# Five places for result tiles, single reads of the first row's last pieces, and two reorderings in attention

## The edit

There are four parts. The result tiles get five places instead of three, two of which lie in the wide block's x (`xst[1]`), whose content is not needed while results are evicted; ScalarE waits for stores before it writes that x again. In the first expert stage the first row's fourth w1/w3 piece and both w2 pieces are no longer loaded early but read once, at their own indices; their issues come straight behind the routing, and the second expert stage's w2 pieces too. In attention, GpSimd adds the rows of three blocks ahead of everything else and those of the others one step at a time, and computes `mgain` in step 4. VectorE takes the gate's top two at the begin of a step instead of its end. (Two stages also share four semaphores now.)

```diff
+EARLY13 = (3, 4)
+EARLY2 = (0, 2)
...
+def transfers(early, nth, r, k):
+    return 2 + (r == 0 and k < early[nth])
...
+def place_y(y):
+    return (0, 1, 2, 3, 4, 0)[y % 6]
+
+def puts_before(y):
+    return 2 * (y // 6) + y % 6 // 5 if place_y(y) == 0 else y // 6
...
-        self.yst = [vf32(179200 + 4096 * i, D) for i in range(3)]
+        self.yst = [vf32(at, D) for at in (179200, 183296, 187392, 151552, 155648)]
...
# route_vector
+    e13, e2 = EARLY13[nth], EARLY2[nth]
...
+    if e13 < P13:
+        v.wait_ge(r.ready13, 1)
+        v.scalar_tensor_tensor(m.idx13[:, e13:P13], cur[:, 0:1].broadcast_to((128, P13 - e13)),
+                               float(P13 * 128), m.row13[:, e13:P13], ALU.mult,
+                               ALU.add).then_inc(r.ready13, 1)
+    if e2 < P2:
...
# route_gpsimd
-    g.wait_ge(r.ready13, 1)
-
-    def first13(k):
-        g.wait_ge(m.s_w13[place13(nth, 0, k)], loaded13(nth, 0, -1, k))
+    g.wait_ge(r.ready13, 1 + (EARLY13[nth] < P13))
+    for k in range(P13):
+        if k < EARLY13[nth]:
+            g.wait_ge(m.s_w13[place13(nth, 0, k)], loaded13(nth, 0, -1, k))
         piece13(g, m, nth, 0, 0, k).then_inc(m.s_w13[place13(nth, 0, k)], 16)
-
-    for k in range(P13 - 1):
-        first13(k)
-    if nth == 0:
-        early13(g, m, 0, P13 - 1).then_inc(m.s_w13[place13(0, 0, P13 - 1)], 16)
     for n, st in enumerate(tiles_of(0, 1)):
         gather(g, m, 2 + n, st).then_inc(m.s_xg[2 + n], 16)
-    if nth == 0:
-        for k in range(P2):
-            early2(g, m, 0, k).then_inc(m.s_w2[place2(0, 0, k)], 16)
-    first13(P13 - 1)
+    g.wait_ge(r.ready2, 1 + (EARLY2[nth] < P2))
+    for k in range(P2):
+        if k < EARLY2[nth]:
+            g.wait_ge(m.s_w2[place2(nth, 0, k)], loaded2(nth, 0, -1, k))
+        piece2(g, m, nth, 0, 0, k).then_inc(m.s_w2[place2(nth, 0, k)], 16)
...
# ffn, gpsimd_program
-        g.wait_ge(m.route[nth].ready2, 1)
-        for k in range(P2):
-            g.wait_ge(m.s_w2[place2(nth, 0, k)], loaded2(nth, 0, -1, k))
-            next2(0, k)
...
# ffn, scalar_program, keep
+            if g % 2 == 1 and g > 1 and n == 0:
+                for z in (y - 3, y - 4):
+                    a.wait_ge(m.s_put[place_y(z)], 16 * (puts_before(z) + 1))
...
# ffn, evictions (ScalarE; VectorE the same)
-                    if y >= 3:
-                        a.wait_ge(m.s_put[y % 3], 16 * (y // 3))
-                    a.activation(m.yst[y % 3][:, 0:512], ps[4 + 2 * (y % 2)], AF.Copy,
+                    if puts_before(y) > 0:
+                        a.wait_ge(m.s_put[place_y(y)], 16 * puts_before(y))
+                    a.activation(m.yst[place_y(y)][:, 0:512], ps[4 + 2 * (y % 2)], AF.Copy,
                                  scale=m.cs[:, st:st + 1]).then_inc(m.s_ya, 1)
...
# attention, gpsimd_program
+        for b in range(3):
+            add_rows(b, 0)
+            if b > 0:
+                add_rows(b - 1, 1)
         g.memset(m.wqt, 0.0).then_inc(s_wz, 1)
...
-        for b in range(NX1 + 1):
-            if b < NX1:
-                add_rows(b, 0)
-            if b > 0:
-                add_rows(b - 1, 1)
-        g.wait_ge(s_gain, 16)
-        g.tensor_scalar(m.mgain, m.gain, m.scal[:, 2:3], None, ALU.mult).then_inc(s_mg, 1)
-        g.wait_ge(s_mg, 1)
-        g.wait_ge(s_bias, 16)
         for s in range(steps):
...
-            if NX1 <= s + 3 < NT:
+            if s + 3 < NT:
                 add_rows(s + 3, 0)
-            if NX1 <= s + 2 < NT:
+            if s + 2 < NT:
                 add_rows(s + 2, 1)
+            if s == 4:
+                g.wait_ge(s_gain, 16)
+                g.tensor_scalar(m.mgain, m.gain, m.scal[:, 2:3], None, ALU.mult).then_inc(s_mg, 1)
...
# attention, vector_program: moved from the end of a step to here, ahead of bn_stats
+            a = s - 10
+            if 0 <= a < NT:
+                b = ORDER[a]
+                n = turn["gate", a, 0]
+                v.wait_ge(s_tev, n + 1)
+                v.max(m.top[:, b * 8:b * 8 + 8], m.att[:, 24:32]).then_inc(s_gtop, 1)
+                v.engine_nop()
+                v.wait_ge(s_gtop, a + 1)
+                v.max_index(m.itop[:, b * 8:b * 8 + 8], m.top[:, b * 8:b * 8 + 8],
+                            m.att[:, 24:32]).then_inc(s_gitop, 1)
```

More of the change, by code:

```diff
@@ L64, in place2, with loads_before @@
     return (P2 * r + k) % RING2
-def loads_before(place, per, nth, r, k):
+def transfers(early, nth, r, k):
+    return 2 + (r == 0 and k < early[nth])
+def loads_before(place, early, per, nth, r, k):
     at = place(nth, r, k)
-    return sum(3 if rr == 0 else 2 for n in range(nth + 1) for rr in range(r if n == nth else NR)
-               for kk in range(per) if place(n, rr, kk) == at)
+    return sum(transfers(early, n, rr, kk) for n in range(nth + 1)
+               for rr in range(r if n == nth else NR) for kk in range(per) if place(n, rr, kk) == at)
 def loaded13(nth, r, ab, k):
-    return 16 * (loads_before(place13, P13, nth, r, k) + ab + (2 if r == 0 else 1))
+    return 16 * (loads_before(place13, EARLY13, P13, nth, r, k) + ab
+                 + transfers(EARLY13, nth, r, k) - 1)
 def loaded2(nth, r, ab, k):
-    return 16 * (loads_before(place2, P2, nth, r, k) + ab + (2 if r == 0 else 1))
+    return 16 * (loads_before(place2, EARLY2, P2, nth, r, k) + ab + transfers(EARLY2, nth, r, k) - 1)
+def place_y(y):
+    return (0, 1, 2, 3, 4, 0)[y % 6]
+def puts_before(y):
+    return 2 * (y // 6) + y % 6 // 5 if place_y(y) == 0 else y // 6
 def sems(nc, es, stage, names):
@@ L211, in __init__ @@
         self.s_row = ring(nc, es, "row", NT)
-        self.s_put = ring(nc, es, "put", 3)
+        self.s_put = ring(nc, es, "put", 5)
         self.s_out = ring(nc, es, "out", NX1)
@@ L216, in __init__ @@
         self.route = [RouteSems(nc, es, name) for name in ("ra", "rb")]
+        self.s_ln = sems(nc, es, "norm", "st mv ln rs")
         self.s_xz, self.s_pz = sems(nc, es, "pro", "xz pz")
@@ L536, in route_vector @@
                     ALU.add).then_inc(r.ready2, 1)
+    if e13 < P13:
[4 more added lines that the diff above has]
+    if e2 < P2:
+        v.wait_ge(r.ready2, 1)
+        v.scalar_tensor_tensor(m.idx2[:, e2:P2], cur[:, 0:1].broadcast_to((128, P2 - e2)),
+                               float(P2 * 128), m.row13[:, e2:P2], ALU.mult,
+                               ALU.add).then_inc(r.ready2, 1)
     width = m.width.rearrange("p (k j) -> p k j", j=8)
@@ L597, in first_stage @@
     s_sc, s_sca, s_mix = sems(nc, es, "pro", "sc sca mix")
-    s_st, s_mv, s_ln, s_rs, s_norm, s_tr, s_tev, s_gate, s_top, s_itop = sems(
-        nc, es, "in", "st mv ln rs norm tr tev gate top itop")
+    s_norm, s_tr, s_tev, s_gate, s_top, s_itop = sems(nc, es, "in", "norm tr tev gate top itop")
+    s_st, s_mv, s_ln, s_rs = m.s_ln
     r = m.route[0]
@@ L659, in gpsimd_program @@
         g.wait_ge(s_x[11], 16)
-        for k in range(P13 - 1):
+        for k in range(EARLY13[0]):
             early13(g, m, 0, k).then_inc(m.s_w13[place13(0, 0, k)], 16)
@@ L809, in result @@
                 for z in range(y0 - tiles(ab + 1), y0):
-                    g.wait_ge(m.s_put[z % 3], 16 * (z // 3 + 1))
+                    g.wait_ge(m.s_put[place_y(z)], 16 * (puts_before(z) + 1))
             g.wait_ge(m.s_ya, y + 1)
             g.wait_ge(m.s_yd, y + 1)
-            put(g, m, nth, y % 3, tiles_of(r, ab)[n]).then_inc(m.s_put[y % 3], 16)
+            put(g, m, nth, place_y(y), tiles_of(r, ab)[n]).then_inc(m.s_put[place_y(y)], 16)
         def after(block, chunks):
@@ L881, in gpsimd_program @@
                 result(r, 1, n)
-        for y in range(first_tile(first + 2 * NR) - 4, first_tile(first + 2 * NR)):
-            g.wait_ge(m.s_put[y % 3], 16 * (y // 3 + 1))
+        for y in range(first_tile(first + 2 * NR) - 5, first_tile(first + 2 * NR)):
+            g.wait_ge(m.s_put[place_y(y)], 16 * (puts_before(y) + 1))
     def tensor_program(t):
@@ L1020, in vector_program @@
                     v.wait_ge(m.s_yp, y + 1)
-                    if y >= 3:
-                        v.wait_ge(m.s_put[y % 3], 16 * (y // 3))
-                    v.tensor_scalar(m.yst[y % 3][:, 512:1024], ps[5 + 2 * (y % 2)],
+                    if puts_before(y) > 0:
+                        v.wait_ge(m.s_put[place_y(y)], 16 * puts_before(y))
+                    v.tensor_scalar(m.yst[place_y(y)][:, 512:1024], ps[5 + 2 * (y % 2)],
                                     m.cs[:, st:st + 1], None, ALU.mult).then_inc(m.s_yd, 1)
@@ L1036, in attention @@
     s_gain, s_bias, s_mg, s_wq, s_wk, s_wz = sems(nc, es, "at", "gain bias mg wq wk wz")
-    s_st, s_mv, s_ln, s_rs, s_n2, s_tw, s_tev = sems(nc, es, "at", "st mv ln rs n2 tw tev")
+    s_n2, s_tw, s_tev = sems(nc, es, "at", "n2 tw tev")
+    s_st, s_mv, s_ln, s_rs = m.s_ln
     s_sim, s_sime, s_top, s_thr, s_pen, s_sc, s_max, s_exp, s_one = sems(
@@ L1073, in sync_program @@
         sync.wait_ge(m.s_yp, first_tile(2 * NR))
-        sync.wait_ge(m.s_put[2], 16 * (first_tile(2 * NR) // 3))
```

(20 more changed lines are left out.)

## What the kernel has to compute

```python
x = x + 0.5 * ffn(layernorm(x))
x = x + attn(layernorm(x))
x = x + 0.5 * ffn(layernorm(x))

def ffn(x):                       # 8 experts, D = 1024, F = 2048
    weights, idx = top_k(softmax(x @ gate_w.T), 2)
    weights /= weights.sum(-1)
    # of each token's two experts e:
    out_e = (silu(x @ w1[e].T) * (x @ w3[e].T)) @ w2[e].T
    return sum(weights * out)

def attn(x):
    sim = x @ x.T / sqrt(D)       # strictly causal
    A = the 8 largest of each row
    score = where(A, (x @ Wq.T) @ (x @ Wk.T).T / sqrt(32), -1e9)
    blended = mix * x + (1 - mix) * softmax(score) @ x
    return gelu(blended * gain + bias) * scale
```

## Baseline

| what | value |
|---|---|
| median of 3 runs | 2026.54 us |
| profiled execution, its own time | 2018.72 us |
| its span (core 1, the slowest) | 2017.0 us |
| spans of the 8 cores | 1975.7 to 2017.0 us |
| TensorE matmul busy | 1728.2 us (86%) |
| VectorE, ScalarE, GpSimd busy | 34%, 30%, 27% |
| share of the chain that ended last | PE 72%, VectorE 11%, DMA 9% |
| attention's first memset on GpSimd (line 1102) begins | 878.23 us |

### Its profile

The page is one execution under the profiler, slowest core; times in us unless marked ns, Lnnn a source line. Parts: engine busy times, 40 slices in busy tenths (PEclk is TensorE's granted clock), DMA queues, the critical chain, the costliest instruction groups (busy, mean ns, idle before and its releaser), DMA issues.

```text
span 2017.0 us, 32975 instructions; the slowest of 8 cores (1975.7 to 2017.0 us)
## 1 busy us (share of the span) xinstructions
PE 1728.2 (86%) x13850; PEld 1246.7 (62%) x13882; DVE 678.5 (34%) x1374; ACT 600.7 (30%) x1049; POOL 551.9 (27%) x494
## 2 busy tenths in 40 slices
PE   3369999999999998934778833999999999998997
PEld 3256777676777776713444412767776777776775
DVE  8612121222222221214987665222222222221222
ACT  4012222222222232213666530222222323222222
POOL 2222222221222221123433242222323223222321
PEclk9989999999999999967999865999999999999999
DMA  9999898988979798068451395889898989999941
GB/s 256 162 167 180 147 176 155 184 141 175 164 161 178 166 185 205 22 142 168 119 143 48 84 180 104 143 139 176 156 174 160 175 153 183 156 184 154 190 72 27
DMA packets 80708, 305.43 MB, mean 151 GB/s; under 512 B 30636, under 2 KB 30636, under 8 KB 69808
## 3 DMA queue, kind: packets, MB, share of 16 engines
q0 software_dynamic: 68464, 268.71, 74.2%
q1 hardware_dynamic: 12096, 34.61, 4.9%
HBM read 915.70 MB, written 67.11 MB: 487 GB/s over the span
## 4 chain that ended last, share of the span: by engine, by line
PE 72%; DVE 11%; DMA 9%; issue 2%; ACT 2%; POOL 2%; another core or an unknown queue 1%; SPq 0%; ACTq 0%; DVEq 0%; POOLq 0%
PE psc L964 24%; PE ps L929 22%; PE ps L936 21%; DMA arena<-yrows 3%; DMA y<-arena,sidx 2%; PE psc L905 2%; PE ps L1417 2%; DMA arena<-w,idx 1%; DVE arena L1187 1%; DMA yrows<-arena,sidx 1%; DVE att L1225 1%; DVE arena L1172 1%; DMA arena<-w 1%; DVE arena L447 1%
## 5 line engine op out<-in xcount | busy, mean ns | idle before, releaser
L929 PE MATMUL ps<-arena 128*128 128x0 bf16 x4096 | 539.4, 275 | 61.1 <-DVE arena L1016 31.9
L936 PE MATMUL ps<-arena 128*128 128x0 bf16 x4096 | 536.8, 274 | 0.0
L964 PE MATMUL psc<-arena 128*128 128x0 bf16 x3072 | 535.5, 336 | 0.3 <-issue 0.3
L1016 DVE TENSOR_TENSOR arena<-ps,arena 128x512 bf16<-128x512 f32 (+1 forms) x512 | 284.6, 558 | 708.6 <-PE ps L936 657.8
L929 PEld LDWEIGHTS ps<-arena 128*128 128x128 bf16 x4096 | 394.5, 99 | 122.9 <-DVE arena L1016 35.9
L936 PEld LDWEIGHTS ps<-arena 128*128 128x128 bf16 x4096 | 401.2, 99 | 52.5
L964 PEld LDWEIGHTS psc<-arena 128*128 128x128 bf16 x3072 | 259.6, 98 | 269.7 <-issue 1.3
L993 ACT ACTIVATE arena<-ps 128x512 bf16<-128x512 f32 (+1 forms) x512 | 249.2, 489 | 530.6 <-PE ps L929 493.7
L1023 DVE TENSOR_SCALAR arena<-psc,cs 128x512 f32<-128x512 f32 x96 | 72.1, 751 | 491.4 <-PE psc L964 454.3
L234 POOL DMA_INDIRECT arena<-w,idx x128 | 127.1, 993 | 403.0 <-PE ps L936 286.1
L1002 ACT ACTIVATE arena<-psc,cs 128x512 f32<-128x512 f32 x96 | 66.0, 687 | 529.0 <-PE psc L964 491.5
(11 more groups left out here) (242 smaller groups left out, 915.4 us busy)
## 6 DMA issues: line engine op xcount, KB each, us to landing
arena<-w POOLq DMA_DIRECT2D x12, 2048.0 KB
arena<-x SPq DMA_DIRECT2D x32, 512.0 KB, 11.4
arena<-yrows POOLq DMA_DIRECT2D x32, 512.0 KB, 8.4
xnrows<-arena SPq DMA_DIRECT2D x32, 256.0 KB, 13.1
y<-arena SPq DMA_DIRECT2D x16, 512.0 KB, 3.4
arena<-w,idx POOLq DMA_INDIRECT x192
arena<-xnrows,gidx POOLq DMA_INDIRECT x96
yrows<-arena,sidx POOLq DMA_INDIRECT x48
```

The costliest lines, as they stand in the source:

```text
L929: mm = t.matmul(pa[:, 0:cap].shape_from_register(shape(r, ab)), w[:, dc * 128:(dc + 1) * 128], x[:, dc * cap:(dc + 1) * cap].shape_from_re ...
L936: mm = t.matmul(pb[:, 0:cap].shape_from_register(shape(r, ab)), w[:, 1024 + dc * 128:1024 + (dc + 1) * 128], x[:, dc * cap:(dc + 1) * cap] ...
L964: mm = t.matmul(ps[4 + 2 * (y % 2) + half].shape_from_register(size), m.h[:, f * 512 + n * 128:f * 512 + (n + 1) * 128], m.w2[place2(nth, ...
L1016: v.tensor_tensor(m.h[:, c * 512:c * 512 + N], ps[2 * (n % 2) + 1][:, 0:N], m.sil[n % 3][:, 0:N], ALU.mult).then_inc(m.s_h, 1)
```

## Forecast, written ahead of the run

TensorE was taken to bound the expert stages, a chain through VectorE, GpSimd and ScalarE attention. Gains 15 + 20 + 17 + 9 = 61 us, less 5 for weight transfers, took 2026.5 to 1970 us, range 1946 to 1997.

## Measured

Faster: a run takes 3.6% less time than it did.

The changed kernel takes 1951.41 us (median of 4 runs, 1947.74 to 1963.28), the kernel before 2026.54 us beside it: the ratio is 0.9639, with a 95% interval of 0.9585 to 0.9692. The profiled execution took 1953.93 us against 2018.72 us. Some executions ran in a slower state of the chip, with a lower granted clock on one die or both; they are left out of all ratios and medians here, and for the kernel with the adds in one go that leaves two executions, of 1957.68 and 1984.91 us, and no ratio.

The account below looks back on a forecast made before the run.

Parts of the forecast that it names:

- Places: Expert stages: with five result places no eviction waits for a store inside a wide block; 20 us gained.
- Start of the first expert stage: The first row's fourth piece, read once, lands before TensorE asks; nearly all 15 us of waiting go.
- 5 us off for weights in general: Deduction of 5 us for weight transfers needed sooner while the DMA engines are already 90% busy.
- Start of attention: GpSimd, adding step by step, reaches VectorE's first blend in time; 17 us gained together.
- the 13 us forecast: Attention's start: 10 us for GpSimd reaching the first blend in time, plus 3 for the gain product.
- The 4 us for what no longer stands ahead of the first add: Attention's start: memset and q/k issues no longer precede GpSimd's first add; about 4 us gained.
- Gate: Attention steps: ScalarE's gate copy, ahead of the Gelu, waits for VectorE's top two; 1 us in each of some nine steps.
- the last steps hang on GpSimd: Attention's late steps depend on GpSimd, which was taken as unchanged there; no gain was counted for them.
- ScalarE's new wait: Before writing the next wide x, about 15 us into the narrow block, ScalarE waits for stores; under 3 us cost.
- The strongest way to slower: Stores take 18 us in every row, ScalarE's wait stalls transposes, adds and weight loads collide; about 2040 us; slower: chance 0.02.

## Review

### Why the prediction was right, and which of its terms were not

**The main cause.** The forecast was 1970 us (1946 to 1997) and faster by over 2%; the kernel takes 1951.4 us, ratio 0.9639 to the kernel before. In a second comparison it takes 1943.6 us and the kernel before 2013.7 us, ratio 0.9654; the kernels with one part put back, told of here, were run in that one. Four gains make it, and the largest are the five places for result tiles: alone they bring the kernel from 2013.7 to 1983.7 us (ratio 0.9845), and without them the changed kernel takes 1981.9 instead of 1943.6 us. The gains are nearly independent: on the mean of the cores, the parts taken out one at a time cost 67 us together, and the whole change brings 64. The forecast had all four mechanisms. Two of its sizes were too small by half or nearly so (places, gate), and two were too large (start of the first stage, start of attention).

**Places: 20 us forecast, 30 to 38 measured.** The mechanism held. With three places, the fourth tile of a wide block is evicted only when the first tile's store has landed. It is best seen in row 6 of the first expert stage of the kernel before, core 6: first VectorE, then GpSimd, then TensorE.

```profile
763.75 0.75 DVE L1023 TENSOR_SCALAR arena<-psc,cs 128x512 f32<-128x512 f32 x1 [0.61 <-PE psc L964]
779.42 0.75 DVE L1023 TENSOR_SCALAR arena<-psc,cs 128x512 f32<-128x512 f32 x1 [14.92 <-DMA yrows<-arena,sidx]
```

```profile
757.02 1.01 POOL L260 DMA_INDIRECT yrows<-arena,sidx  x1 [10.44 <-DVE arena L1023]
...
780.93 0.96 POOL L260 DMA_INDIRECT yrows<-arena,sidx  x1 [14.70 <-DVE arena L1023]
782.19 1.03 POOL L242 DMA_INDIRECT arena<-w,idx  x1 [0.30 <-issue]
```

```profile
767.53 1.04 PE L936 MATMUL ps<-arena 128*128 128x0 bf16 x8
780.88 1.89 PE L929 MATMUL ps<-arena 128*128 128x0 bf16 x8 [12.32 <-DVE arena L1016]
```

The first tile's store, issued at 757.02, holds its place until the fourth tile's eviction starts at 779.42. TensorE gets two chunks further and then stands for 12.32 us, and GpSimd's next weight load waits until 782.19 as well. When TensorE goes on, its granted clock is 0.50 from 780.90 to 783.50 us, the lower of its two levels, 1.2 GHz, and eight matmuls take 1.89 us instead of 1.04. The Trainium skill ("TensorE: Matmul & The Clock Gate", Part 1, What's actually happening) says that the throttled state is the default and activity releases it; the trace agrees, with a granted clock of 0.78 and 0.88 in the two stretches of 20 us around the stall and 1.00 before and after them. Row 6 of that core went from 100.8 to 88.8 us with the change, no other part of which acts there.

What failed is the size. The forecast took 20 us from the waits of a single core, on which VectorE lost 20 us to stores of the second expert stage, and left a part of TensorE's 31.9 us of waiting behind VectorE to other causes. Almost all of it was this: on the same core 7.8 us are left with the places alone, 24 us less. Nor is one core enough: on core 6 VectorE waited 28.4 + 25.2 us for stores where the forecast's core had 8.7 + 19.8, and TensorE's wait behind VectorE runs from 9.1 us on core 4 to 36.2 us on core 3. The Trainium skill ("Perfetto Trace Analysis", Optimization Strategy) holds that a gap that keeps coming back on the engine that should be saturated can mean too few buffers; the trace agrees, since the gap recurred at the end of wide blocks and left with two more.

**Start of the first expert stage: 15 us forecast, 8 to 9 kept.** TensorE's 15.2 us for the fourth piece did go, and the first narrow block became 18.7 us shorter. But the forecast wrote nearly all of it down as gain and took only 5 us off for weights in general. With only the old loads of the first row put back, the changed kernel takes 1951.8 instead of 1943.6 us. The rest of the stage gave 9.9 us back (705.7 us with the old loads, 715.6 with the new ones), 7.4 of them in row 0: the w2 pieces are now asked for 18 us sooner than before, and they aren't there. On core 6 TensorE waits 4.9 us for them between 92 and 215 us, its granted clock is 0.66 from 130 to 140 us, in and behind the longest of these waits (4.3 us), and ScalarE's longest wait for a w2 tile in that stretch is 14.6 us instead of 7.4 before. The second read itself was empty here, so that the first row's expert is the one that was loaded early: the bytes moved are 305.43 MB with and without the three early loads of 2048 KB, and in the kernel before the indirect loads of that stretch land in 3.3 us and the direct ones in 31.1 us (median from issue). It cost its place in the queue, behind two w2 transfers.

**Start of attention: 17 us forecast, 10 to 13 measured.** GpSimd does come to the first blend in time and waits 7.20 us for it. The term assumed that the blend itself would be ready as early as before. It is not. On the mean of the cores, GpSimd takes the blend up 1.5 us after VectorE starts it and not 14.1, which is 12.6 of the 13 us forecast; but from the first statistics to the blend it took 34.2 us before and 37.2 after, and 34.0 with the adds back in one go, so 3 us are lost ahead of it. The statistics of the third block come 1.8 us later than before and those of the seventh 3.1 us; the q/k issues that now stand between the adds and the gain product that now runs beside VectorE (below) lie in that stretch, and no run separates them. The 4 us for what no longer stands ahead of the first add are there: 27.0 us to the first statistics with the adds in one go, 23.0 us with the change. In the first comparison that term was only 1.2 us, 25.1 against 23.9.

**Gate: 9 us forecast, 16 to 19 measured.** The forecast was that ScalarE's gate copy, and with it the Gelu behind it, waits for VectorE's top two in each step. With the top two back at the end of a step the kernel takes 1962.6 instead of 1943.6 us, and the stretch from the first to the last residual 231.9 instead of 215.3 us. VectorE waits for the Gelu 13 times and 32.6 us then, and 5 times and 17.2 us with the change. The mechanism is as forecast, the per-step size of 1 us is not. It was read from VectorE's 1.25 us of idle time in one step, and taken for nine. The steps' lengths (residual to residual, means over 8 cores) show that it grows with the block: 15.6 to 14.2 us in the fourth interval, 17.5 to 15.6 in the seventh, 20.6 to 17.7 in the eleventh. The top eight and the mask before the gate's top two grow with the width, the Gelu hung behind all of them, and with it VectorE's next residual. So eight intervals, each shorter by 1.2 to 2.9 us, make the 16. That the last steps hang on GpSimd and win nothing held (11.7 and 11.9 us with and without).

**ScalarE's new wait: under 3 us forecast.** It is 8.1 us on ScalarE in two places of core 6, and TensorE waits 4.7 us for these writes of x where the kernel before had 2.4 on that core. Over the 8 cores it is 3.4 us on the mean, 9.4 at most, and was 3.8 before, so the term held. As written, ScalarE waits for the stores of the last wide block's third and fourth tiles, and the fourth lies outside x; no run asks for less. The strongest way to slower, 2040 us through this wait, did not come about.

**The sum.** The terms 15 + 20 + 17 + 9 - 5 gave 56 us. By the runs, each part taken out of the whole change, they are 8 + 38 + 13 + 19, some 79 us by the slowest core, where the whole brings 70. The errors went both ways, and the underestimate of the stores and of the gate outweighs the rest: 1951.4 us lies only 5 us inside the lower end of the range, and that it lies inside owes something to the terms that were too large.

### What to carry to other kernels

A wait of TensorE behind an eviction is often a wait for a store: follow it one engine further, and on every core, before you size it, for the wait that costs most may be on a core that isn't shown. A load that comes to nothing still has its place in its queue; put what is needed first, first, and expect that a stage that starts sooner asks sooner for its next weights. In a software pipeline, a small operation that another engine waits for belongs at the begin of a step, ahead of the wide ones: its cost is that of everything ahead of it, and grows with it.

### What the runs showed of the hardware

How long a store holds its place: on core 6 of the kernel before, the store of the wide block's first tile, 512 KB, lands 22.3 us after its issue in row 6, and 3.4 to 16.0 us after it in the other seven rows of the first expert stage. At 748.57 us, just ahead of row 6's stores, SyncE issues eight loads of 512 KB of x for attention, which are the likely reason, but no run moves them. The busy share of the DMA engines is 0.96 to 1.02 between 740 and 780 us, and it was no less in the 40 us before. Row 6 of the first expert stage takes 96.7 us on the mean of the cores in the changed kernel without the places and 89.8 us with them.

VectorE's mask over 384 elements beside GpSimd's gain product, which runs from 895.35 to 898.51 us in the kernel after, on VectorE's timeline:

```profile
897.01 1.72 DVE L1267 TENSOR_SCALAR arena<-arena,att 128x384 bf16<-128x384 f32 x1
```

and the same instruction in the kernel with the adds and the gain product ahead of the steps:

```profile
899.49 0.42 DVE L1267 TENSOR_SCALAR arena<-arena,att 128x384 bf16<-128x384 f32 x1
```

Beside GpSimd it takes 1.30 us longer and ends 0.2 us after GpSimd's. The Trainium skill ("SBUF — State Buffer", Who interferes with whom) says that the two engines share a pair of ports as an exclusive lock, that only some of VectorE's instructions take it, a tensor_scalar in its fast modes among them, and that the engine that comes second is blocked until the first is done. The trace agrees: VectorE's top eight over the same 384 elements, right ahead of the mask and also beside the gain product, takes 0.56 us in both kernels.

Open is one number of the pages: reads from HBM fell from 915.70 to 903.12 MB, while the bytes moved stayed at 305.43 MB. It goes with the early loads, for it is 915.70 MB again in the changed kernel with these put back. But 12.58 MB are six pieces of 2048 KB, and three are loaded less; why six are counted when the bytes moved are the same, no run shows.
